# Subtracting the attention maxima: transposed to rows once, then one product per tile

**Profile.** How to read it: one execution, slowest core, us unless ns; L and a number is a source line. 1 busy time by engine, 2 the same in 40 slices (tenths; PEclk the granted TensorE clock), 3 DMA queues, 4 the chain that set the end, 5 groups by cost and what they waited for, 6 DMA issues and landing times. The chain is left out here.

```text
span 1189.0 us, 22525 instructions; the slowest of 8 cores (1174.0 to 1189.0 us)
## 1 busy us (share of the span) xinstructions
PE 1043.1 (88%) x7452; PEld 894.8 (75%) x7548; DVE 867.3 (73%) x1576; ACT 804.8 (68%) x2522; POOL 651.2 (55%) x801
## 2 busy tenths in 40 slices
PE   4499999999999999799998999999999998808998
PEld 3388888888888888689877888888888877704543
DVE  4344877887788778877897677877977787686754
ACT  3358787768877887577865785778777877304554
POOL 2332585767576667654947476666665767341000
PEclk9689999989999999999998997999999999558999
DMA  3132032203220422022201331032112220000000
GB/s 84 36 85 57 21 89 72 49 7 91 53 49 6 93 69 52 3 67 60 59 13 23 79 90 31 14 82 61 42 29 70 68 77 1 9 0 19 5 5 10
DMA packets 39490, 54.52 MB, mean 46 GB/s; under 512 B 11280, under 2 KB 29136, under 8 KB 39248
## 3 DMA queue, kind: packets, MB, share of 16 engines
q1 hardware_dynamic: 39216, 52.78, 18.6%
q10 hardware_dynamic: 160, 0.30, 0.1%
HBM read 5.85 MB, written 1.05 MB: 6 GB/s over the span
## 5 line engine op out<-in xcount | busy, mean ns | idle before, releaser
L1158 PE MATMUL bank<-kv_part,pick 128*128 128x256 f32 x1536 | 254.4, 303 | 3.9 <-DVE k_selected L1329 3.2
L1426 DVE TENSOR_REDUCE o_tok<-v_prod 128x128 f32<-128x512 f32 (+2 forms) x124 | 184.4, 1508 | 45.9 <-POOL v_prod L795 45.6
L1158 PEld LDWEIGHTS bank<-kv_part,pick 128*128 128x128 f32 x1536 | 207.2, 196 | 13.4 <-issue 5.2
L1137 PEld LDWEIGHTS bank<-v_block_mean,prob_t 128*128 128x128 f32 x1536 | 197.2, 198 | 24.6 <-issue 21.5
L1137 PE MATMUL bank<-v_block_mean,prob_t 128*128 128x34 f32 x1536 | 199.4, 276 | 11.0 <-ACT prob_t L921 10.1
L921 ACT ACTIVATE prob_t<-bank 128x512 f32<-128x512 f32 x192 | 114.8, 598 | 98.9 <-PE bank L1107 98.1
L598 POOL TENSOR_TENSOR v_prod<-v_sel,exps 128x512 f32<-128x512 f32 x124 | 134.0, 1081 | 75.9 <-DVE o_tok L1426 57.7
L1329 DVE TENSOR_TENSOR k_selected<-bank,tok_queries 128x256 f32<-128x256 f32 x256 | 104.4, 418 | 93.0 <-ACT v_sel L832 92.7
L1316 DVE TENSOR_REDUCE c_scores<-bank 128x2 f32<-128x512 f32 (+1 forms) x192 | 131.8, 686 | 19.3 <-PE bank L1088 13.7
L832 ACT ACTIVATE v_sel<-bank 128x256 f32<-128x256 f32 x256 | 97.3, 380 | 70.0 <-PE bank L1158 69.5
L753 POOL TENSOR_TENSOR v_prod<-tok_queries,tok_keys 128x256 f32<-128x256 f32 (+1 forms) x64 | 105.1, 1657 | 46.6 <-DVE f_scores L1305 45.3
(11 more groups left out here) (283 smaller groups left out, 2197.7 us busy)
## 6 DMA issues: line engine op xcount, KB each, us to landing
q_stack<-q_parts SPq DMA_DIRECT2D x256, 128.0 KB, 2.3
k_stack<-k_part SPq DMA_DIRECT2D x256, 32.0 KB, 1.9
prev_keys<-tok_keys SPq DMA_DIRECT2D x32, 63.5 KB
prev_values<-tok_values_gates SPq DMA_DIRECT2D x32, 63.5 KB
w_in<-attn_w SPq DMA_DIRECT2D x4, 396.0 KB, 3.6
q_parts<-moe_w SPq DMA_DIRECT2D x1, 1024.0 KB, 6.6
conv_w_raw<-conv_w SPq DMA_DIRECT2D x2, 288.0 KB, 4.8
tokens_dram<-tokens SPq DMA_DIRECT2D x2, 256.0 KB, 2.1
```

Of the source, the lines that this page charges most:

```text
L1137: last = mm(PV[:, i * VW:(i + 1) * VW], prob_t[k % 2][:, tile_cols(f * len(tiles) + i)], vc[g][:, f, head, :], start=f == 0, stop=f == nk - 1)
L1158: last = mm(GA[n % 2][:, t * 2 * GD:(t + 1) * 2 * GD], pick[k % 2][:, tile_cols(f * len(tiles) + j - tiles[0])], cols, start=f == 0 and a ...
L1426: v.tensor_reduce(o_tok[:, j, :], src.rearrange("p c n -> p n c"), X_AXIS, ALU.add).then_inc(m["o_ready"], 1)
```

**Timings so far.**

| what | value |
|---|---|
| time, median of 3 runs | 1187.3 us |
| profiled execution | 1190.73 us, span 1189.0 us (slowest of 8 cores, 1174.0 to 1189.0) |
| TensorE products busy | 1043.1 us, 88% of the span |
| TensorE weight loads busy (overlap the products) | 894.8 us, 75% |
| VectorE busy | 867.3 us, 73% |
| ScalarE busy | 804.8 us, 68% |
| GpSimd busy | 651.2 us, 55% |
| products with minus identity / identity, L1107 | 112.9 us x512 / 92.8 us x512 |
| low parts of the maxima on ScalarE, L906 | 116.1 us x512, 285 ns each |
| mean granted TensorE clock, slowest core | 0.934 |

**Task.**

```python
kc, vc = kb.mean(3), vb.mean(3)                       # means of blocks of 4 keys and values
sc = jnp.einsum('bhsd,bhnd->bhsn', q, kc) * scale
cmask = blk_end[None, :] <= t[:, None]
pc = msoftmax(sc, cmask[None, None])                  # softmax: the row's maximum is subtracted
oc = jnp.einsum('bhsn,bhnd->bhsd', pc, vc)
sel_scores = jnp.where(not_own[None, None], pc, -1.0)
top_idx = jax.lax.top_k(sel_scores, NSEL - 1)[1]      # NSEL = 2: the best block beside the own one
# own and picked block are attended in full (of), the last W = 2 keys too (ow)
o = g[..., 0:1] * oc + g[..., 1:2] * of + g[..., 2:3] * ow
```

**Patch.** The two parts of a unit's maxima are written as columns of one 128x128 tile (zero elsewhere), high in columns 0 to 3, low in 4 to 7. TensorE multiplies it with the identity into the free half of the bank of the compressed output, so that the parts stand as rows. ScalarE copies the whole 128x128 result to SBUF. One product per tile, with a column of signs (minus one at the row of high, plus one at that of low) spread over 128 columns, then subtracts both parts at once. The transpose stands between the gather and the first hit, the copy between the kept gather and the pick. The minus identity is gone.

```diff
-        max_part = [[sb(f"max{i}_part{part}", [P, TILES, GH], F32R) for part in range(2)] for i in range(GROUPS)]
+        max_pair = [sb(f"max_parts{i}", [P, P], F32R) for i in range(2)]
+        max_rows = sb("max_rows", [P, P], F32R)
+        row_signs = sb("row_signs", [P, MOST], F32R)        # MOST = 4
...
+        ROWS_AT = CHUNK // 2
... ScalarE, max_parts
-                    high, low = max_part[g]
+                    high, low = (max_pair[k % 2][:, lo:lo + len(tiles)] for lo in (0, MOST))
                     act.wait_ge(m["max_ready"], gi * UNITS + k + 1)
-                    copy(high[:, js, head], c_sc[g][:, 0, js, head]).then_inc(m["high_max"], 1)
+                    copy(high, c_sc[g][:, 0, js, head]).then_inc(m["high_max"], 1)
...
+                def keep_rows(gi, g, k):
+                    act.wait_ge(m["rows_done"], gi * UNITS + k + 1)
+                    copy(max_rows[:], PV[:, ROWS_AT:ROWS_AT + P]).then_inc(m["rows_copied"], 1)
... ScalarE, step
                     if three:
                         keep_selected(*three, 0)
+                    if one:
+                        keep_rows(*one)
                     if two:
                         pick_first(*two)
... TensorE, scores_t
-                    pe.wait_ge(m["low_max"], u0 + k + 1)
...
-                    for part, ident in zip(max_part[g], (st.minus_ident_r, st.ident_r)):
-                        for i, j in enumerate(tiles):
-                            last = mm(by_half[:, :, i * P:(i + 1) * P], part[:, j, head:head + 1].to_broadcast([P, P]),
-                                      ident[:].unsqueeze(1).to_broadcast([P, nk, P]), start=False,
-                                      stop=part is max_part[g][1] and i == len(tiles) - 1)
+                    pe.wait_ge(m["rows_copied"], u0 + k + 1)
+                    for i in range(len(tiles)):
+                        last = mm(by_half[:, :, i * P:(i + 1) * P], row_signs[:, i:i + 1].to_broadcast([P, P]),
+                                  max_rows[:].unsqueeze(1).to_broadcast([P, nk, P]), start=False, stop=i == len(tiles) - 1)
                     last.then_inc(m["scored_t"], 1)
+                def transpose_max(gi, g, k):
+                    pe.wait_ge(m["low_max"], gi * UNITS + k + 1)
+                    pe.wait_ge(m["cmp_copied"], gi * UNITS + k + 1)
+                    mm(PV[:, ROWS_AT:ROWS_AT + P], max_pair[k % 2][:], st.ident_r[:], start=True, stop=True).then_inc(m["rows_done"], 1)
... TensorE, step
                     if three:
                         gather(*three, 0)
+                    if one:
+                        transpose_max(*one)
                     if two:
                         first_hit(*two, follows(two))
... VectorE, once at the start
+                tt(row_signs[:], st.ident_f[:, MOST:2 * MOST], st.ident_f[:, 0:MOST], ALU.subtract).then_inc(m["signs_ready"], 1)
+                for t in max_pair:
+                    v.memset(t[:].bitcast(F32), 0.0).then_inc(m["signs_ready"], 1)
```

More of the change, by code:

```diff
@@ L272, in _ @@
                 nc.scalar.activation(st.ident_r[:], st.ident_f[:], ACT.Copy).then_inc(rounded, 1)
-                nc.scalar.activation(st.minus_ident_r[:], st.ident_f[:], ACT.Copy, scale=-1.0).then_inc(rounded, 1)
                 def image_signs(b):
@@ L302, in _ @@
                                          ps_t[b][:, :].rearrange("p (r m d) -> p m r d", m=HALVES, d=D), ACT.Copy).then_inc(t_copied, 1)
-                act.wait_ge(rounded, 2)
+                act.wait_ge(rounded, 1)
             @block.tensor
@@ L423, in attention_phase @@
         vc = [sb(f"v_block_mean{i}", [P, HALVES, GH, VW], F32) for i in range(GROUPS)]
+        MOST = len(UNIT_TILES[0])
         hot_t = [sb(f"hot_t{i}", [P, CHUNK], BF16) for i in range(2)]
@@ L459, in attention_phase @@
         GA = [st.bank[3], st.bank[4]]
+        ROWS_AT = CHUNK // 2
         AX = [st.bank[1], st.bank[5]]
         names = """w_split w_split2 ln_step var_ready rstd_ready h_ready
-            centred gained qk_split tok_copied k_low v_low scored max_ready high_max low_max
+            centred gained qk_split tok_copied k_low v_low scored max_ready high_max low_max rows_done rows_copied signs_ready
             hot_ready first_done pick_ready gathered sel_copied k_prod_ready k_sel_ready
@@ L900, in max_parts @@
                     js = slice(tiles[0], tiles[-1] + 1)
-                    high, low = max_part[g]
+                    high, low = (max_pair[k % 2][:, lo:lo + len(tiles)] for lo in (0, MOST))
                     act.wait_ge(m["max_ready"], gi * UNITS + k + 1)
-                    copy(high[:, js, head], c_sc[g][:, 0, js, head]).then_inc(m["high_max"], 1)
+                    copy(high, c_sc[g][:, 0, js, head]).then_inc(m["high_max"], 1)
                     act.wait_ge(m["high_max"], gi * UNITS + k + 1)
-                    for j in tiles:
-                        last = nc.scalar.activation(low[:, j, head:head + 1], c_sc[g][:, 0, j, head:head + 1], ACT.Identity,
-                                                    bias=high[:, j, head:head + 1].bitcast(F32), scale=-1.0)
+                    for i, j in enumerate(tiles):
+                        last = nc.scalar.activation(low[:, i:i + 1], c_sc[g][:, 0, j, head:head + 1], ACT.Identity,
+                                                    bias=high[:, i:i + 1].bitcast(F32), scale=-1.0)
                     last.then_inc(m["low_max"], 1)
+                def keep_rows(gi, g, k):
+                    act.wait_ge(m["rows_done"], gi * UNITS + k + 1)
+                    copy(max_rows[:], PV[:, ROWS_AT:ROWS_AT + P]).then_inc(m["rows_copied"], 1)
                 def hot_keys(gi, g, k):
@@ L1182, in _ @@
                     piece(p)
+                pe.wait_ge(m["signs_ready"], 3)
                 for gi in range(GIS):
@@ L2065, in build_constants @@
     st.ident_f = sb("identity_f32", [P, P], F32)
-    st.minus_ident_r = sb("minus_identity", [P, P], F32R)
     st.ident_r = sb("identity_f32r", [P, P], F32R)
```

**Estimate beforehand.** TensorE, the fullest engine, was taken to bound the attention units: 77 us removed, 28 us of transposes added, 29 us lost standing for ScalarE, copies otherwise hidden; 20 to 25 us net gain, 1165 us, range 1134 to 1200.

**Outcome.** Change in run time: +1.1%.

The changed kernel takes 1198.4 us (median of 4 runs, 1197.3 to 1208.1) against 1187.6 us: a ratio of 1.0109 over the single executions, 95% interval 1.0061 to 1.0158 (the two medians alone give 1.0091). It is slower, by about 1.1%. The profiled execution took 1208.06 us, the longest of the four, with a span of 1206.3 us.

What follows compares the result with a forecast made beforehand.

Steps and rivals of the forecast that it cites:

- the term for the gain: Attention units on TensorE: removing half of the subtracting products takes 40 + 37 = 77 us off it.
- TensorE bounds the units, so work taken off it pays.: Attention, 59 to 1020 us: TensorE is fullest, busy 200.6 of 220 us; less work shortens units unless a new wait arises.
- Halving saves 77 us of TensorE.: Subtracting products: 0.31 us saved in each of 128 two-tile units, 0.58 us in each of 64 four-tile units.
- The transposes cost 28 us of TensorE, and standing for a late ScalarE another 29 us.: Per unit one 128-column product, about 0.145 us; at the transpose TensorE stands 0.6 us in perhaps 48 units.
- The copy of the rows hides, and ScalarE has room for 58 us.: ScalarE: 192 copies at 0.30 us fit on average, mostly hidden behind the first-hit and transposed score products.
- The way to the other side: ScalarE-TensorE round sets the step, 58 us of copies add almost whole, about 1215 us; slower by over 0.5%: chance 0.22.
- A fall of the granted clock: Part of the slower case, about 1215 us: TensorE's standing lowers its granted clock as well; no separate size given.

**Why the prediction was wrong.**

The main cause of the measured outcome, 1198.4 us instead of 1187.6 (ratio 1.0109), is the new round trip: TensorE, which runs its products in order, now stands ahead of the transpose for ScalarE's parts and compressed output, and that takes back what the halved products give. (Ratios, in brackets, are over single executions, each against the kernel before run beside it.) With half of the products alone the kernel took 1154.3 us (0.9677); with the transpose and its waits added, but no copies, 1195.6 us (1.0037). The waits alone, without a transpose, took it to 1178.0 us (0.9876). In the profile TensorE is idle 44.3 us ahead of the transposes, mostly for the parts: the compressed output was ready 0.11 us after them, in the median. The forecast was 1165 us, 20 to 25 us faster, and its sum failed mainly in the term for the gain.

- *TensorE bounds the units, so work taken off it pays.* Right in kind: halving the subtracting products alone saved 38 us.
- *Halving saves 77 us of TensorE.* This is the step that failed, by a factor of two. The 0.31 and 0.58 us per unit were the distance from the first set of products to the second; one set alone still holds the engine 0.32 and 0.58 us. The second set, the one that goes, held it 0.23 and 0.45 us, 58 us in all. Of these, 38 us reached the end: with half of the products TensorE waits more for VectorE's maxima (11.1 to 18.6 us on one core), and all the waits of its products on that core rose by 17 us. The mean granted clock over the eight cores was lower too, 0.935 over four executions against 0.942 over 19 of the kernel before; what that cost is not shown. The other engines were closer behind TensorE than a sum over TensorE alone can see.
- *The transposes cost 28 us of TensorE, and standing for a late ScalarE another 29 us.* Right in mechanism and near in size: together they cost about 43 us, where the forecast had 57. The waits alone cost 24 us; products of the same size that wait for nothing cost 6 us (0.9677 to 0.9728, intervals that overlap), though in the changed kernel they hold the engine 0.122 us each, 23 us in all. That is 30 us one by one; the 13 us more of the two together stay unexplained. The forecast took ScalarE to be late by 0.6 us in a quarter of the units; the product waited for it in 83 of 192, 0.53 us each. The pieces of this term were each off, so that the sum came near is partly luck.
- *The copy of the rows hides, and ScalarE has room for 58 us.* Nearly right. Copies of the same shape, out of SBUF and waited for by nobody, gave 1187.5 us, no change (0.9986). Their durations add up to 58 us, but they raised ScalarE's busy time by only 32 us. With the subtraction waiting for the copies the time rose by some 9 us (1.0037 to 1.0109), which is not shown to be more than noise, as the intervals touch.
- *The way to the other side: the copies come whole onto the round between the engines, 1215 us.* The side was the measured one, and the round trip was its cause, but by the waits at the transpose and not by the copies' time. A fall of the granted clock, which this way named too, is hardly seen: 0.941 as the mean of four executions, against 0.942 over 19 of the kernel before.

In ratios: -0.032 for half of the products, +0.036 for the transpose with its waits, +0.007 for the copies make +0.011. The forecast had -0.065, +0.048 and 0.

With the transpose placed later, right ahead of the transposed scores, the kernel took 1229.6 us (1.0305): the weight loads of the subtraction then stood for the copy of the rows in 185 of 192 units of one core (81.8 us), its products in 136 (37.6 us). Two hand-overs in a step where there had been one leave one of them exposed at either place that was tried.

The Trainium skill, TensorE: Matmul & The Clock Gate, section "Step-by-step: what each phase is for", says that products stay in program order and that only weight loads are pulled ahead. The trace agrees: with the waits put between the gather and the first hit, and no transpose, the first hit stood 38.0 us for ScalarE's results that it does not read.

The Trainium skill, Perfetto Trace Analysis, section "Identifying the Most-Contended Engine", says that the busy share of products is not a good measure of how close TensorE is to its roofline, and names the busy share of weight loads as one to use. The trace agrees that product time misleads: with the same number of products the kernel with the later transpose is some 23 us slower than the changed one and shows more product time (1060.4 against 1036.1 us) but slightly less weight-load time (862.4 against 870.0). In the kernel before, the shares were 88% for products and 75% for weight loads.

**What to carry to other kernels.**

Price the removal of a set of pipelined products by the distance from that set's start to the next work (0.23 and 0.45 us here), not by that of a neighbouring set (0.31 and 0.58 us), and expect the engines just behind to take part of it. Where work is taken off an engine by adding a trip to another engine and back, count the hand-overs: each is a place where an in-order engine can stand, and later work that does not need the result stands with it. Adding the waits without the work, and the work without the waits, are cheap ways to price the two apart.

**What was not expected of the hardware.**

- 192 more activations of 302 ns each on ScalarE, at 68% busy, raised its busy time by 32 us (804.8 to 836.9) and left the kernel's time as it was (0.9986, 0.9959 to 1.0013), while 192 waits that add no work to any engine cost some 24 us.
- The mean granted clock over the eight cores was 0.942 before (19 executions), 0.935 with half of the products and 0.938 with half of them and 192 more 128-column products (four executions each). More waiting of TensorE does not go with a lower mean throughout: the waits of its products on one core were 134.7 us before and 152.0 us with half, but 163.4 us with the later transpose, where the mean was 0.946 (four executions). What set the mean, and what it cost, is not shown.
